# A vision tokenizer's second GELU: split into fp16 halves before the exchange between partitions instead of after it

## Chip, cores and metric

The kernel runs on one core of a Trainium2 chip. The metric is the device time of one execution in microseconds, the median of several runs; a lower time is better. The profile is of one further execution, with its own time.

## The reference, cut to what matters

The input is 16 images of 3 x 112 x 112. Each is cut into 49 patches of 16 x 16 pixels, so there are 784 patches, and every patch goes alone through a small convolutional tower. The parts that bear on the change are these.

```python
x = _conv2d(x, conv1_w, conv1_b)            # 3 -> 64 channels, 3x3, on a 16x16 patch
residual = x
x = gelu(group_norm(x, gn1))                # 32 groups of 2 channels
x = _conv2d(x, rconv1_w, rconv1_b)          # 64 -> 64
x = gelu(group_norm(x, gn2))                # the second GELU
x = residual + _conv2d(x, rconv2_w, rconv2_b)
x = _conv2d(x, proj_w, proj_b, stride=16)   # 64 x 256 values -> 192 per patch
```

Then follow position embeddings, two attention layers with layer norms and a mixture of eight experts on 784 tokens of 192 values.

## The kernel before

`tokenizer` computes the part above and `tower` what follows. Everything after the second GELU is linear, so `tokenizer` first folds the third convolution into the projection. The result is a weight of 64 channels x 256 pixels x 192 outputs. It stays in SBUF as `wc`, split into a high and a low fp16 part (fp32 values are kept as the sum of two fp16 values, high = the rounded value, low = the rest). Partition p of `wc` holds channel p mod 64; partitions 0 to 63 have the upper half of the patch's pixels and 64 to 127 the lower half.

The main stage goes over the patches in 98 octets (`OCTS`) of 8. A tile of an octet, as `g1` or `g2r`, has 128 partitions: channels of four patches in the upper 64, of the other four in the lower 64, with 256 pixels each. Seven octets make a group of 56 patches (`HG`), and there are 14 groups. The work of one octet n:

- TensorE: `conv1` (from the image rows `im2`, fetched three to four steps ahead by `load_im`), `conv2` of 27 taps and parts with 4 matmuls each, `average` (one small matmul that averages statistics over a group norm's two channels, placed inside conv2 before its ninth term), and a share of `product`, which multiplies the second GELU's values of a whole group by `wc`. A product has 64 pairs of pixels, some nine of them in each step, begun three steps after the group's last octet.
- VectorE: the statistics of both convolutions (`stats1`, `stats2`), `front` (sums up to `rs`), `middle` (`ms` and `vv`, after the average), `coefs` (scale and bias `gn`, after GpSimd's power), and `take`, which adds a finished product to `res`, twice in 14 steps.
- ScalarE: `gelu1`, `gelu2` (both read PSUM), `high1` and `high2`, which round a GELU's output to fp16.
- GpSimd: `power` (1/sqrt of the variance for the norms), `low1` and `low2`, which subtract the high part from the fp32 value.
- SP: `load_im` and `swap`.

The product needs partitions that hold pixel halves for all eight patches, while `gelu2` has patch halves with all pixels. `swap` exchanges them: four DMAs copy `g2r` (fp32) to `g2s`. Then `high2` and `low2` read `g2s` and write `g2_h` and `g2_l` with the pixel as the outer index and the patch inner, so that the stationary operand of one pixel, `g2_h[s][:, q, :]`, is 56 adjacent fp16 values.

All orders are written out by hand. Every engine has a step function (`pe_step`, `act_step`, `dve_step`, `pool_step`, `sp_step`), and `slots` runs it for 11 steps, then six passes of a loop of 14, then three steps. Engines meet only through counting semaphores: `p_gn` counts finished `coefs`, `p_g2` finished `gelu2`, `p_h2` and `p_l2` the two parts, `p_sw` the exchange, `p_acc` the finished products. `power(b)`, `middle(b)` and `coefs(b)` serve at once the first norm of octet b and the second norm of octet b - 3. In ScalarE's step n stand gelu1(n + 2), gelu2(n - 1), high1(n + 2), high2(n - 2). In GpSimd's step n stand power(n + 2), low1(n + 1), low2(n - 3), and between power and low1 it waits until `gn` is there.

Of the kernel before, what the change touches and what calls it, by code (L numbers as in the profile page):

```python
# [67 lines left out]
def tokenizer(nc, a, res, ident, expo, PS):  # L68


    with ExitStack() as ctx:
# [45 lines left out]
        g2s = sb("g2s", [128, 2, NBAT, HALF])  # L117
        g1_0, g1_1 = (g[:, :, :].rearrange("p a b -> p (a b)") for g in g1)
# [55 lines left out]
        p_sw = sem("p_sw")  # L174
# [49 lines left out]
        def _(sp):  # L224
# [66 lines left out]
            def sp_step(n, s, load=True):  # L291
                if load:
                    sp.wait_ge(p_c1, n * 2 + 6)
                    load_im(n + 4, s)
                if not isinstance(n, int) or n >= 1:
                    swap(n - 1, 1 - s)

            for n in range(-2, 2):
                sp_step(n, n % 2)
            with sp.Fori(1, 46) as i:  # L300
                for s in range(2):
                    sp_step(i * 2 + s, s)
            for n in range(92, OCTS + 1):
                sp_step(n, n % 2, load=n + 4 < OCTS)

        @block.tensor
        def _(pe):
# [134 lines left out]
            def product(G, s, pairs):  # L442

                if pairs[0] == 0:
                    pe.wait_ge(p_l2, G * GO + GO)
                    need(pe, p_take, G * 4)
                for i in pairs:
                    for h in range(2):
                        q, at = 2 * i + h, slice(CH * h, CH * h + HG)
                        pe.matmul(accp[at, 0:2 * E], g2_h[s][:, q, :], wc[:, q, :, :], start=(i == 0),  # L450
                                  stop=(i == HALF // 2 - 1), skip_group_check=True)
                    for h in range(2):
                        q, at = 2 * i + h, slice(CH * h, CH * h + HG)
                        mm = pe.matmul(accp[at, 0:E], g2_l[s][:, q, :], wc[:, q, 0, :], start=False,  # L454
# [4 lines left out]
            def pe_step(i, u):  # L459
# [8 lines left out]
                if ahead >= 0:  # L468
                    product(i * 2 + ahead, ahead % 2, pairs[:5])
# [13 lines left out]
            product(NHG - 1, 1, list(range(HALF // 2)))  # L483

        @block.scalar
        def _(act):
# [102 lines left out]
            def high2(n, s, gs, at, G):  # L589

                act.wait_ge(p_sw, n * 64 + 64)
                need(act, p_acc, G - 1)
                act.activation(g2_h[gs][:, :, at:at + NBAT], g2s[:, s].rearrange("p n q -> p q n"), ACT.Copy)\  # L593
                    .then_inc(p_h2, 1)

            def act_step(i, u):
# [8 lines left out]
                if u >= 2:  # L605
                    high2(n - 2, u % 2, (u - 2) // GO % 2, NBAT * ((u - 2) % GO), i * 2 + (u - 2) // GO)
# [5 lines left out]
            act_step(0, OCTS + 1)  # L612
# [206 lines left out]
        def _(pool):  # L819
# [21 lines left out]
            def low2(n, s, gs, at):  # L841

                pool.wait_ge(p_h2, n + 1)
                pool.tensor_tensor(g2_l[gs][:, :, at:at + NBAT], g2s[:, s].rearrange("p n q -> p q n"),  # L844
                                   g2_h[gs][:, :, at:at + NBAT], ALU.subtract).then_inc(p_l2, 1)

            def pool_step(i, u):
                n = i * 14 + u
                if u <= OCTS:
# [4 lines left out]
                if u >= 3:  # L854
# [624 lines left out]
```

## Time and profile before

| | |
|---|---|
| median of 3 runs | 1718.85 us (1715.54 to 1721.17) |
| profiled execution, its own time | 1715.65 us |
| its span | 1713.9 us |
| main stage, first to last first GELU | 297 to 1242 us |
| mean granted clock of TensorE | 0.924 |

The page of the profile gives each engine's busy time and share of the span:

```profile
PE 1486.2 (87%) x21235; PEld 937.4 (55%) x21235; DVE 906.6 (53%) x2789; ACT 889.3 (52%) x1488; POOL 655.0 (38%) x311
```

PE is TensorE's matmuls, PEld its weight loads (which lie beside matmuls), DVE VectorE, ACT ScalarE, POOL GpSimd, SPq the DMA queue of SP. Shares are over all stages. The exchange's DMAs are `g2s<-g2r`, the images' are `im<-x_dram`.

### The profile page before, as it was taken

What the parts mean: (1) busy time and instruction counts of PE and PEld (TensorE: products, weight loads), DVE (VectorE), ACT (ScalarE), POOL (GpSimd) and SP (SyncE); (2) the same over time, 40 slices, a digit from 0 to 9 for tenths busy, and PEclk for the clock granted to TensorE, in tenths of its full rate; (3) what the DMA queues carried; (4) which work ended last, traced back from release to release, by engine and by line L of the source; (5) the groups of instructions that cost most, each with busy time, mean ns of one, the idle gap of its engine ahead of it and who ended that gap; (6) DMA issues with size and microseconds to landing.
All of it is one profiled execution on the core that took longest, in us unless ns stands there. A gap on an engine that the chain in (4) does not pass through costs nothing. (4 is left out here: it accounts for less than half of the span.)

```text
span 1713.9 us, 52816 instructions
## 1 busy us (share of the span) xinstructions
PE 1486.2 (87%) x21235; PEld 937.4 (55%) x21235; DVE 906.6 (53%) x2789; ACT 889.3 (52%) x1488; POOL 655.0 (38%) x311
## 2 busy tenths in 40 slices
PE   2999758788998999899899899899977468699996
PEld 1778635344554555455455455455555346566664
DVE  7555431445565565455465455456530656576664
ACT  4444300466676676577577577577642213264442
POOL 3000000366665667567567567567651000000000
PEclk9999969889999999999999999999998668699997
DMA  4544560233434334344344344334325000011100
GB/s 106 177 127 119 151 132 10 69 90 94 102 102 110 83 101 109 83 104 105 85 102 106 85 103 105 91 99 102 93 50 137 3 28 2 2 46 38 55 1 15
DMA packets 138703, 142.33 MB, mean 83 GB/s; under 512 B 13367, under 2 KB 121023, under 8 KB 138464
## 3 DMA queue, kind: packets, MB, share of 16 engines
q1 hardware_dynamic: 137792, 136.31, 31.1%
q8 instruction: 156, 2.56, 0.6%
q10 hardware_dynamic: 704, 3.05, 0.6%
q14 instruction: 51, 0.42, 0.1%
HBM read 76.95 MB, written 11.89 MB: 52 GB/s over the span
## 5 line engine op out<-in xcount | busy, mean ns | idle before, releaser
L435 PE MATMUL bank<-imgs,r_h 64*64 64x480 f16 (+1 forms) x7056 | 455.5, 390 | 39.2 <-issue 39.2
L568 ACT ACTIVATE g<-bank,gn 128x256 f32<-128x256 f32 x392 | 189.1, 563 | 366.8 <-DVE gn L783 366.8
L832 POOL TENSOR_TENSOR vv<-vv,expo 128x8 f32<-128x8 f32 x101 | 165.3, 1636 | 529.2 <-DVE vv L770 529.2
L435 PEld LDWEIGHTS bank<-imgs,r_h 64*64 64x64 f16 x7056 | 211.2, 109 | 214.3 <-issue 76.4
L844 POOL TENSOR_TENSOR mid<-g2s,mid 128x1024 f16<-128x1024 f32 x98 | 264.4, 2698 | 5.3 <-ACT mid L593 3.8
L450 PE MATMUL bank<-big,mid 128*56 128x384 f16 x1792 | 236.7, 328 | 9.5 <-POOL mid L844 8.2
L838 POOL TENSOR_TENSOR imgs<-g,imgs 128x1024 f16<-128x1024 f32 x98 | 202.6, 2067 | 78.5 <-DVE gn L783 78.5
L454 PE MATMUL bank<-big,mid 128*56 128x192 f16 x1792 | 220.9, 247 | 0.0
L435 PE MATMUL bank<-imgs,r_l 64*64 64x480 f16 (+1 forms) x3528 | 207.9, 377 | 0.0
L593 ACT ACTIVATE mid<-g2s 128x1024 f16<-128x1024 f32 x98 | 198.0, 2020 | 3.1 <-DMA g2s<-g2r 3.1
L746 DVE BATCH_NORM_STATS2 stat<-bank 128x6 f32<-128x256 f32 x392 | 139.3, 417 | 108.4 <-PE bank L435 108.4
L578 ACT ACTIVATE g2r<-bank,gn 128x256 f32<-128x256 f32 x392 | 190.2, 584 | 11.1 <-DMA g2s<-g2r 11.1
L1216 POOL TENSOR_TENSOR ln_r<-ln_r,expo 112x7 f32<-112x7 f32 x4 | 5.9, 1479 | 395.5 <-DVE ln_r L1238 395.5
L351 PE MATMUL bank<-imgs,mid 64*64 64x512 f16 (+1 forms) x2592 | 146.6, 379 | 0.0
L435 PEld LDWEIGHTS bank<-imgs,r_l 64*64 64x64 f16 x3528 | 103.3, 107 | 78.1 <-issue 2.6
L739 DVE BATCH_NORM_STATS2 stat<-bank 128x6 f32<-128x256 f32 x392 | 137.8, 412 | 4.5 <-PE bank L408 4.4
L351 PEld LDWEIGHTS bank<-imgs,mid 64*64 64x64 f16 x2592 | 120.6, 107 | 23.6 <-issue 1.0
L450 PEld LDWEIGHTS bank<-big,mid 128*56 128x56 f16 x1792 | 98.9, 107 | 53.6 <-POOL mid L844 8.5
L779 DVE TENSOR_TENSOR gn<-vv,gamma 128x8 f32<-128x8 f32 x101 | 16.9, 167 | 180.4 <-POOL vv L832 180.4
L454 PEld LDWEIGHTS bank<-big,mid 128*56 128x56 f16 x1792 | 99.2, 107 | 17.1
L1092 PE MATMUL bank<-q_T,w1s 96*128 96x392 f16 x576 | 100.9, 333 | 8.3 <-DVE w2s L1317 6.6
L586 ACT ACTIVATE imgs<-g 128x1024 f16<-128x1024 f32 x98 | 107.2, 1093 | 0.1
(190 smaller groups left out, 1817.8 us busy)
## 6 DMA issues: line engine op xcount, KB each, us to landing
g2s<-g2r SPq DMA_DIRECT2D x392, 128.0 KB, 2.4
im<-x_dram SPq DMA_DIRECT2D x294, 134.7 KB
g<-in_proj SPq DMA_DIRECT2D x48, 256.0 KB, 3.7
w<-in_w SPq DMA_DIRECT2D x16, 576.0 KB, 5.3
z_dram<-mid SPq DMA_DIRECT2D x96, 68.3 KB
mid<-z_dram SPq DMA_DIRECT2D x6, 1093.5 KB, 11.0
x_dram<-big ACTq DMA_DIRECT2D x2, 1488.4 KB, 10.3
big<-in_x SPq DMA_DIRECT2D x3, 784.0 KB, 8.7
```

Source lines behind the costliest of these rows:

```text
L351: mm = pe.matmul(o[:, :, lo:hi, :], w[CH * r:CH * r + CH, t, :], img(s, part)[CH * r:CH * r + CH, :, 8 * h + lo + dy - 1:8 * h + hi + dy - ...
L435: mm = pe.matmul(o[:, :, lo:hi, :], w[CH * r:CH * r + CH, t, :], img(s, part)[CH * r:CH * r + CH, 2 * h:2 * h + 2, lo + dy - 1:hi + dy - 1 ...
L450: pe.matmul(accp[at, 0:2 * E], g2_h[s][:, q, :], wc[:, q, :, :], start=(i == 0), stop=(i == HALF // 2 - 1), skip_group_check=True)
L454: mm = pe.matmul(accp[at, 0:E], g2_l[s][:, q, :], wc[:, q, 0, :], start=False, stop=(i == HALF // 2 - 1), skip_group_check=True)
L568: op = act.activation(g1[s][:, k, :], c1p[k // 2][:, (k % 2) * PIX:(k % 2) * PIX + PIX], ACT.Gelu, bias=gn[s][:, 1, 0, k:k + 1], scale=gn[ ...
L578: op = act.activation(g2r[:, k, :], cab[s][k // 2][:, (k % 2) * PIX:(k % 2) * PIX + PIX], ACT.Gelu, bias=gn[1 - s][:, 1, 1, k:k + 1], scal ...
L593: act.activation(g2_h[gs][:, :, at:at + NBAT], g2s[:, s].rearrange("p n q -> p q n"), ACT.Copy)\
L739: op = dve.bn_stats(st[k][:, 0, n, :], c1p[n // 2][:, (n % 2) * PIX:(n % 2) * PIX + PIX])
L746: op = dve.bn_stats(st[k][:, 1, m, :], cab[1 - k][m // 2][:, (m % 2) * PIX:(m % 2) * PIX + PIX])
L832: pool.tensor_tensor(vv[:, 2], vv[:, 1], expo[:, 0:2 * QN].rearrange("p (l n) -> p l n", l=2), ALU.pow)\
L838: pool.tensor_tensor(inner(img(s, 1)), g1[s][:, :, :].rearrange("p n (r q) -> p n r q", q=P), inner(img(s, 0)), ALU.subtract).then_inc(p_i ...
L844: pool.tensor_tensor(g2_l[gs][:, :, at:at + NBAT], g2s[:, s].rearrange("p n q -> p q n"), g2_h[gs][:, :, at:at + NBAT], ALU.subtract).then ...
```

## The change

The second GELU is split before the exchange and not after it. `high2` and `low2` now read `g2r`, write flat into `g2p` (the old `g2s` memory, seen as two buffers of two fp16 parts), and `swap` copies both parts with eight DMAs, straight into `g2_h` and `g2_l`. There the patch is the outer index and the pixel the inner one, so the product's stationary operand `g2_h[s][:, :, q]` takes 56 values that lie 256 bytes apart. `high2` moves one step forward on ScalarE, `low2` moves one step forward on GpSimd and stands before `power` there. `swap` moves one step back, has a semaphore for each buffer, and waits for the product before last when a group begins. `gelu2` waits for `low2` of the octet before and no longer for the exchange, the product waits for the exchange and no longer for `low2`. SP's steps are written out with a loop of 14 in place of a loop of two.

```diff
-        g2_h = [mid[...].bitcast(F16).rearrange("p (q n) -> p q n", n=HG) for s in range(2)]
+        g2_h = [mid[...].bitcast(F16).rearrange("p (n q) -> p n q", n=HG) for s in range(2)]
+        g2p = g2s[:, :, :, :].rearrange("p s n q -> p (s n q)").bitcast(F16)\
+            .rearrange("p (s m n q) -> p s m n q", s=2, m=2, n=QN)
...
-            def swap(n, s):
-                need(sp, p_l2, n - 1)
-                sp.wait_ge(p_g2, n + 1)
-                for top in range(2):
-                    for h in range(2):
-                        sp.dma_start(g2s[CH * h:CH * h + CH, s, QN * top:QN * top + QN, :],
-                                     g2r[CH * top:CH * top + CH, :, HALF * h:HALF * h + HALF]).then_inc(p_sw, 16)
+            def swap(n, s, gs, at, G):
+                if at == 0:
+                    need(sp, p_acc, G - 1)
+                for m, dst, done in ((0, g2_h[gs], p_h2), (1, g2_l[gs], p_l2)):
+                    sp.wait_ge(done, n + 1)
+                    for top in range(2):
+                        for h in range(2):
+                            sp.dma_start(dst[CH * h:CH * h + CH, at + QN * top:at + QN * top + QN, :],
+                                         g2p[CH * top:CH * top + CH, s, m, :, HALF * h:HALF * h + HALF]).then_inc(p_sw[s], 16)
+            def sp_step(i, u):
+                n = i * 14 + u
+                if u + 4 < OCTS:
+                    sp.wait_ge(p_c1, n * 2 + 6)
+                    load_im(n + 4, u % 2)
+                if u >= 2:
+                    swap(n - 2, u % 2, (u - 2) // GO % 2, NBAT * ((u - 2) % GO), i * 2 + (u - 2) // GO)
...
-                        pe.matmul(accp[at, 0:2 * E], g2_h[s][:, q, :], wc[:, q, :, :], start=(i == 0),
+                        pe.matmul(accp[at, 0:2 * E], g2_h[s][:, :, q], wc[:, q, :, :], start=(i == 0),
...
             def gelu2(n, s):
                 act.wait_ge(p_gn, n + 4)
-                need(act, p_sw, n * 64)
+                need(act, p_l2, n)
...
-            def high2(n, s, gs, at, G):
-                act.wait_ge(p_sw, n * 64 + 64)
-                need(act, p_acc, G - 1)
-                act.activation(g2_h[gs][:, :, at:at + NBAT], g2s[:, s].rearrange("p n q -> p q n"), ACT.Copy)\
-                    .then_inc(p_h2, 1)
+            def high2(n, s, rounds):
+                act.wait_ge(p_g2, n + 1)
+                need(act, p_sw[s], rounds * 128)
+                act.activation(g2p[:, s, 0].rearrange("p n q -> p (n q)"), g2r_f, ACT.Copy).then_inc(p_h2, 1)
...
-                if u >= 2:
-                    high2(n - 2, u % 2, (u - 2) // GO % 2, NBAT * ((u - 2) % GO), i * 2 + (u - 2) // GO)
+                if 1 <= u <= OCTS:
+                    high2(n - 1, (u - 1) % 2, i * 7 + (u - 1) // 2)
...
-            def low2(n, s, gs, at):
+            def low2(n, s, rounds):
                 pool.wait_ge(p_h2, n + 1)
-                pool.tensor_tensor(g2_l[gs][:, :, at:at + NBAT], g2s[:, s].rearrange("p n q -> p q n"),
-                                   g2_h[gs][:, :, at:at + NBAT], ALU.subtract).then_inc(p_l2, 1)
+                need(pool, p_sw[s], rounds * 128)
+                pool.tensor_tensor(g2p[:, s, 1].rearrange("p n q -> p (n q)"), g2r_f,
+                                   g2p[:, s, 0].rearrange("p n q -> p (n q)"), ALU.subtract).then_inc(p_l2, 1)
             def pool_step(i, u):
                 n = i * 14 + u
+                if u >= 2:
+                    low2(n - 2, u % 2, i * 7 + (u - 2) // 2)
                 if u <= OCTS:
                     power(n + 2)
                     pool.wait_ge(p_gn, n + 3)
                 if 0 <= u + 1 < OCTS:
                     low1(n + 1, (u + 1) % 2)
-                if u >= 3:
-                    low2(n - 3, (u - 3) % 2, (u - 3) // GO % 2, NBAT * ((u - 3) % GO))
```

## Rows read from the trace of the kernel before

**Rows 1.** Windows, main stage: length, busy us of engines (instructions), PEclk, DMA share, GB/s

```profile
440.00:1235.00 795.00, 766.33 (x12296) 434.02 (x12290) 434.73 (x1599) 535.88 (x818) 519.82 (x246) 0.98 0.39 99
```

**Rows 2.** Timeline, ScalarE, one step: start us, length us, line, names [idle before]

```profile
800.27 1.93 ACT L568 ACTIVATE g<-bank,gn 128x256 f32<-128x256 f32 x4 [2.58 <-DVE gn L783]
...
803.87 1.09 ACT L586 ACTIVATE imgs<-g 128x1024 f16<-128x1024 f32 x1
804.82 2.01 ACT L593 ACTIVATE mid<-g2s 128x1024 f16<-128x1024 f32 x1
809.44 1.93 ACT L568 ACTIVATE g<-bank,gn 128x256 f32<-128x256 f32 x4 [2.60 <-DVE gn L783]
```

**Rows 3.** Timeline, GpSimd, the same step: low1, low2, power

```profile
800.31 2.07 POOL L838 TENSOR_TENSOR imgs<-g,imgs 128x1024 f16<-128x1024 f32 x1 [0.78 <-DVE gn L783]
802.34 2.69 POOL L844 TENSOR_TENSOR mid<-g2s,mid 128x1024 f16<-128x1024 f32 x1
807.07 1.64 POOL L832 TENSOR_TENSOR vv<-vv,expo 128x8 f32<-128x8 f32 x1 [2.04 <-DVE vv L770]
```

**Rows 4.** Timeline, VectorE, the same step: rr in `front`, then vv in `middle`

```profile
804.24 0.82 DVE L753 TENSOR_TENSOR rr<-stat,sbias 128x16 f32<-128x16 f32 x1
...
806.62 0.17 DVE L768 SCALAR_TENSOR_TENSOR vv<-ms 128x8 f32<-128x8 f32 x1
806.82 0.17 DVE L770 SCALAR_TENSOR_TENSOR vv<-vv,ms 128x8 f32<-128x8 f32 x1
```

**Rows 5.** Timeline, TensorE, the same step: weight loads, and two pairs' matmuls

```profile
801.34 0.11 PEld L408 LDWEIGHTS bank<-im,c_w 81*64 81x64 f16 x2 [0.41 <-ACT g L568]
...
802.07 0.33 PE L450 MATMUL bank<-big,mid 128*56 128x384 f16 x2
...
802.32 0.33 PE L450 MATMUL bank<-big,mid 128*56 128x384 f16 x2
...
804.10 1.46 PEld L435 LDWEIGHTS bank<-imgs,r_h 64*64 64x64 f16 x32 [0.23 <-issue]
805.98 0.30 PEld L416 LDWEIGHTS bank<-rs,avg 128*128 128x128 f32 x2 [0.41 <-DVE rs L761]
```

**Rows 6.** Timelines, rr at other places, and the low2 beside the second

```profile
336.83 0.17 DVE L753 TENSOR_TENSOR rr<-stat,sbias 128x16 f32<-128x16 f32 x1
...
1243.70 2.70 POOL L844 TENSOR_TENSOR mid<-g2s,mid 128x1024 f16<-128x1024 f32 x1
...
1244.29 2.14 DVE L753 TENSOR_TENSOR rr<-stat,sbias 128x16 f32<-128x16 f32 x1
```

**Rows 7.** Timeline, ScalarE: first GELU, the first, two around a jump, the last

```profile
297.18 1.93 ACT L568 ACTIVATE g<-bank,gn 128x256 f32<-128x256 f32 x4 [47.42 <-DVE gn L783]
...
544.65 1.93 ACT L568 ACTIVATE g<-bank,gn 128x256 f32<-128x256 f32 x4 [2.95 <-DVE gn L783]
561.83 1.93 ACT L568 ACTIVATE g<-bank,gn 128x256 f32<-128x256 f32 x4 [10.66 <-DVE gn L783]
...
1241.64 1.93 ACT L568 ACTIVATE g<-bank,gn 128x256 f32<-128x256 f32 x4 [3.10 <-DVE gn L783]
```

**Rows 8.** Timeline, end of the stage: the last swap's issues, the last product's first load

```profile
1269.51 2.58 SPq L288 DMA_DIRECT2D g2s<-g2r  x4
...
1278.63 0.12 PEld L450 LDWEIGHTS bank<-big,mid 128*56 128x56 f16 x2 [8.52 <-POOL mid L844]
```

**Rows 9.** Timelines of SP and TensorE, and a window's row as in rows 1

```profile
805.06 2.72 SPq L288 DMA_DIRECT2D g2s<-g2r  x4
808.08 2.79 SPq L266 DMA_DIRECT2D im<-x_dram  x3
...
336.68 3.29 PE L435 MATMUL bank<-imgs,r_h 64*64 64x512 f16 x32 [1.46 <-issue]
...
337.00:340.00 3.00, 3.00 (x33) 1.38 (x25) 0.53 (x4) 2.37 (x2) 0.00 (x0) 0.50 0.57 127
```

**Rows 10.** Timeline, GpSimd, before the main stage: a subtraction of 1792 values

```profile
33.97 3.50 POOL L827 TENSOR_TENSOR big<-big 112x1792 f16<-112x1792 f32 x1 [13.04 <-ACT big L495]
```

More of the change, by code:

```diff
@@ L173, in tokenizer @@
         p_g2 = sem("p_g2")
-        p_sw = sem("p_sw")
+        p_sw = [sem("p_sw0"), sem("p_sw1")]
         p_h2 = sem("p_h2")
@@ L280, in _ @@
                         .then_inc(v_in[c], 16)
-            def swap(n, s):
-                need(sp, p_l2, n - 1)
-                sp.wait_ge(p_g2, n + 1)
-                for top in range(2):
-                    for h in range(2):
-                        sp.dma_start(g2s[CH * h:CH * h + CH, s, QN * top:QN * top + QN, :],
-                                     g2r[CH * top:CH * top + CH, :, HALF * h:HALF * h + HALF]).then_inc(p_sw, 16)
-            def sp_step(n, s, load=True):
-                if load:
-                    sp.wait_ge(p_c1, n * 2 + 6)
[L294 to L304, printed above, removed]
+            def swap(n, s, gs, at, G):
[10 more added lines that the diff above has]
+                if u + 4 < OCTS:
+                    sp.wait_ge(p_c1, n * 2 + 6)
+                    load_im(n + 4, u % 2)
+                if u >= 2:
+                    swap(n - 2, u % 2, (u - 2) // GO % 2, NBAT * ((u - 2) % GO), i * 2 + (u - 2) // GO)
+            for u in range(-2, 0):
+                sp_step(0, u)
+            for u in range(11):
+                sp_step(0, u)
+            with sp.Fori(0, 5) as i:
+                for j in range(14):
+                    sp_step(i, 11 + j)
+            for u in range(81, OCTS + 2):
+                sp_step(0, u)
         @block.tensor
@@ L440, in _, with product @@
             QP = [0, 10, 19, 28, 37, 46, 55, 64]
-            def product(G, s, pairs):
+            def product(G, s, pairs, loads=()):
                 if pairs[0] == 0:
-                    pe.wait_ge(p_l2, G * GO + GO)
+                    for k, c in enumerate(loads):
+                        pe.wait_ge(p_sw[k], c * 128)
                     need(pe, p_take, G * 4)
@@ L468, in pe_step @@
                 if ahead >= 0:
-                    product(i * 2 + ahead, ahead % 2, pairs[:5])
+                    product(i * 2 + ahead, ahead % 2, pairs[:5], [i * 7 + (ahead * GO + GO + 1 - k) // 2 for k in range(2)])
                 if later:
@@ L482, in _ @@
             product(NHG - 2, 0, list(range(QP[4], QP[7])))
-            product(NHG - 1, 1, list(range(HALF // 2)))
+            product(NHG - 1, 1, list(range(HALF // 2)), [OCTS // 2, OCTS // 2])
         @block.scalar
@@ L859, in _ @@
             slots(pool, pool_step)
-            for u in range(OCTS, OCTS + 3):
+            for u in range(OCTS, OCTS + 2):
                 pool_step(0, u)
```

7 lines of the change are left out of this document (3 added, 4 removed).

## The prediction

> **What bounds the kernel now.** I read the windows first, then the timelines of one step engine by engine, then the intervals between steps. From 440 to 1235 us TensorE is busy 766 of 795 us at a clock of 0.98, ScalarE 536, GpSimd 520 [rows 1]. That looks like a kernel bound by TensorE alone. The timelines say more. One octet of patches takes 9.17 us: the first GELU starts at 800.27 and again at 809.44 [rows 2]. In it TensorE stops twice for 0.41 us: at the averaging matmul it waits for VectorE's rs, at conv1 for the first GELU [rows 5]. So TensorE and the normalisation chain are nearly equally long: average (805.98), vv (806.62 and 806.82), GpSimd's power (807.07 to 808.71), gn, first GELU at 809.44 [rows 2 to 5]. I count times within a step from the start of the first GELU, t = 0. Power starts at t = 6.80, and from its start to the next first GELU is 2.37.
>
> The reader should also see rr, a VectorE add of 16 elements that lasts 0.82 us [rows 4]. It begins at 804.24 while low2 runs on GpSimd, and ends at 805.06, 0.03 after low2 (802.34 + 2.69) [rows 3, 4]. At 1244.29 it lasts 2.14 us and again ends with low2 (1243.70 + 2.70 = 1246.40); at 336.83, with no low2 beside it, it lasts 0.17 [rows 6]. A VectorE add of two SBUF tensors waits for the whole GpSimd operation.
>
> **The change, part by part.**
>
> *high2 (ScalarE).* It now reads g2r and writes g2p flat, instead of scattering 1024 values with a stride. The nearest row is high1, same size, in rows of 16: 1.09, against 2.01 for high2 now [rows 2]. I take 1.07 (bounds 0.95, high1's start to the next start, and 2.01). It follows high1, starts at 803.87 + 0.95 = t 4.55 as now, and ends at t 5.62. It no longer waits for the swap.
>
> *low2 (GpSimd).* Also flat. The nearest row is low1, 1024 values, 2.07; low2 now takes 2.69 [rows 3]. The 1792-value subtraction takes 3.50 [rows 10], so (3.50 - 2.07)/768 = 1.86 ns a value, and the length follows the values, not the layout. I take 2.07, bounds 1.0 (half of it, with no row as low) and 2.69.
>
> *Its place.* This decides. Before, GpSimd's order was power(n+2), low1(n+1), low2(n-3): low2 worked on data long there, at t 2.07 to 4.76, in GpSimd's gap before power. Now pool_step(n) begins with low2(n-2), ahead of power(n+2), and it waits for high2(n-2), the last thing ScalarE does in the step before. Behind the waiting low2 stand power, low1 and everything that hangs on power: gn, both GELUs, high1, high2. That closes a ring in every step: first GELU, second GELU, high1, high2, low2, power, gn, next first GELU. The signal between engines costs 0.08 (806.82 + 0.17 to 807.07), so low2 runs from t 5.70 to 7.77. Power, ready at t 6.80 before, comes after it.
>
> *The lock.* Does VectorE's middle part (vv) come before low2? conv1 still waits for the first GELU (t 1.07), conv2 follows 2.76 later and 32 loads take 1.46 [rows 5], so the average can be at t 5.29, now without rr's wait, as no low2 runs at t 3.9. The first vv operation follows 0.64 after it (805.98 to 806.62), t 5.93: low2 has held GpSimd since 5.70. If the vv operations (two SBUF inputs) wait like rr, the first ends at 7.77 + 0.03, the second 0.20 later, and power starts 0.08 after that: 8.08. The step is then 8.08 + 2.37 = 10.45 us. If they do not wait, power follows low2 back to back (7.73), and the step is 10.10. Only rr, a tensor_tensor, shows the wait here; vv are scalar_tensor_tensor. I take 10.45, as the operands are of the same kind. The Trainium skill (SBUF — State Buffer, "SBUF: two separate sides") says that a VectorE operation with two SBUF inputs and a GpSimd operation exclude each other for the whole instruction, whichever starts first; by that rule the step is 10.45, without it 10.10.
>
> *The weights' stride (TensorE).* A pair of the product is two loads and two matmuls twice; pairs start every 0.25 us (802.07, 802.32) [rows 5]. Loads of 56 columns lie under the streams. No load in this trace has a stride, so it is unpriced. Lower end: nothing. Upper end by the nearest strided row, high2's 2.01 against 1.09: a load of 0.107 becomes 0.20. If two of four stay hidden, 0.40 a pair, +0.15 times 9.14 pairs = +1.4 us a step; if none, 0.79 a pair, +5.0 us. The average may be 1.84 us late (vv from 5.93 to 7.77) before it costs anything, so +1.4 is free in the ring and +5.0 costs 3.2 a step. I take nothing. The Trainium skill (SBUF — State Buffer, "Door 1: The DMA port swizzle") says that reads pay when each falls in another 16-byte line, which 256 bytes always do; that speaks for the +1.4 at least, and by it the last product (64 pairs, nothing beside it) alone would add 10 us.
>
> *The exchange (SP).* Eight DMAs a step of 64 partitions by four runs of 256 B, instead of four with runs of 512 B. Four issues take 2.72 us [rows 9], so SP issues 2 x 2.72 + 2.79 for the images = 8.23 us of a step of 10.45. load_im stands first in the step, the low half last. What waits for the exchange waits long after it: high2 of the same buffer about 12 us, the product some 19 us after its last octet. Every seventh step the first swap waits for the product before last to end (t about 3.8), some 8 us later than it would go; load_im behind it is then late by 6 us and has two steps of cover. Nothing, unless issues last over 0.95 us each. The second GELU now waits for low2 of the octet before, long over.
>
> *Sum.* Between the first and last first GELU, 297.18 to 1241.64, are 97 intervals [rows 7]: three before the first high2 (26.5 us), 68 of 9.17, 15 of mean 9.64 (where VectorE takes a product: it has spare time in the new ring), six of mean 10.64 held by TensorE's own issue, and five of mean 17.13 at the jump back of the loop, as 544.65 to 561.83. An interval longer than the ring is not lengthened: the jump stops TensorE, and the ring waits beside it. So 68 x (10.45 - 9.17) = 86.8, 15 x (10.45 - 9.64) = 12.1, together 98.9. At the end, swap, high2 and low2 take 9.1 us from issue to product (1269.51 to 1278.63) [rows 8]; new: high2 1.15, four issues 2.72, and then the swap, 9.1 - 2.0 - 2.7 - 0.1 = 4.3: 8.2, so -1.0. The profiled execution took 1715.65 (span 1713.9), 0.2% under the median 1718.85: 1715.65 + 98.9 - 1.0 = 1813.6. **I predict 1814 us**, 5.6% slower. ScalarE loses 0.94 x 98 = 92 us of work and GpSimd 61, and neither shows.
>
> **Rivals.**
> A. *A shorter ring*: no lock on vv, or low2 nearer 1.5 us. Steps of 10.1 give 69.8: 1784; of 9.9, 1768. For: no stt has been seen waiting. Against: rr, and 1.86 ns a value.
> B. *TensorE becomes the bound*, by strided loads or by its clock. The new ring leaves TensorE idle about 1.6 us at once; at 336.68, after an idle of 1.46, its 32 matmuls took 3.29 us, with the granted clock at 0.50 (the level of 1.2 GHz) [rows 9], so 1.6 of it would be saved at 2.4 GHz. One such fall costs TensorE about its slack. With the +1.4 of the loads it passes the slack by about 1.2: steps of 11.7 give 209, 1924. Loads all exposed: steps of 13.6, +378, and 35 in the last product: 2128.
> C. *The exchange becomes the bound*: with runs of half the size an issue lasting 1.1 us instead of 0.68 makes SP 11.6 us a step: about +200, 1914. The Trainium skill (DMA: Bandwidth & Descriptors, "Specifications") asks for 512 B or more in a transfer for full rate, which the new runs miss. Against: the number of runs in a DMA is unchanged, and transfers are far off the path.
> D. *Faster*: GpSimd's flat subtraction is so quick that the ring is shorter than TensorE. Without lock the ring is 8.03 + low2, so it needs low2 under 1.14 us; with lock under 0.8. At 1.0 and no lock the step is 9.03 and rr's wait of 0.65 is gone: 68 x 0.14 and as much again from the 15, some -15: 1700. Against: no 1024-value operation of GpSimd here is under 2.07.
> That the change does not do what it says I give no chance: the orders are in the code.
>
> **How the numbers follow.** Forecast 0.62 (1795 to 1835), A 0.15, B 0.12, C 0.03, D 0.08. The range goes from A's 1768 up to 1868, which is low2 as long as now (steps of 11.07, +153); outside it lie most of B, C and D, some 0.2. A difference of 0.3% (5 us) is what the measurement can tell. Slower holds the forecast, A, B and C: 0.92; D splits into 0.06 faster and 0.02 same.
>
> **What would show it.** First GELU starts 10.4 to 10.5 us apart, in a pattern with no longer interval where VectorE takes; low2 at once after high2, power 0.3 after low2; the first vv operation stretched to 1.9 us and rr down to 0.17; TensorE waiting at conv1 for the first GELU some 1.7 us a step; pairs still 0.25 us apart; jumps back still 17 us. Steps of 10.1 with vv at 0.17 would show A, pairs of 0.4 us B, a TensorE clock under 0.9 in the loop its other half. The forecast is wrong if power runs before low2's end, or if steps stay at 9.2.

## The result and the profile after

The changed kernel takes 1834.18 us (median of 4 runs, 1831.99 to 1836.8) against 1719.94 us for the kernel before on the same chip: ratio 1.067, 95% interval 1.0645 to 1.0694. The forecast was 1814 us with a range of 1768 to 1868. Sign, mechanism and range held; the time is 20 us over the forecast, and several steps of the reasoning were wrong without moving the forecast much. The profiled execution took 1834.79 us, span 1833.0.

The page of the changed kernel, first the busy times as in the table of before, then the costliest groups (busy us, mean ns of one | idle time before and what ended it), last the exchange's transfers (KB each, us to landing):

```profile
PE 1524.8 (83%) x21235; PEld 1030.9 (56%) x21235; DVE 952.3 (52%) x2789; ACT 801.4 (44%) x1488; POOL 606.8 (33%) x311
...
L851 POOL TENSOR_TENSOR g2s<-g2r,g2s 128x1024 f16<-128x1024 f32 x98 | 208.7, 2130 | 355.5 <-ACT g2s L601 347.6
...
L462 PEld LDWEIGHTS bank<-big,mid 128*56 128x56 f16 x1792 | 220.6, 228 | 0.9 <-issue 0.2
...
L458 PEld LDWEIGHTS bank<-big,mid 128*56 128x56 f16 x1792 | 198.8, 202 | 13.3 <-issue 7.4
...
mid<-g2s SPq DMA_DIRECT2D x784, 64.0 KB, 2.1
```

ScalarE does 88 us less work than before and GpSimd 48 less, and the kernel is slower: none of that work was what the step waited for. What the step waits for now is in the first group: `low2` waits 347.6 us in 98 octets, 3.5 us each, for the `high2` just made.

The window of the main stage, columns as in [rows 1]:

```profile
440.00:1335.00 895.00, 793.85 (x12220) 510.36 (x12210) 474.84 (x1586) 459.52 (x810) 476.10 (x244) 0.98 0.37 87
```

TensorE is busy 89% of it against 96% in [rows 1], at the same granted clock of 0.98: the new idle time did not lower the clock.

The timelines of one step and a bit, ScalarE, GpSimd, VectorE and TensorE's weight loads one after another, to be read beside [rows 2 to 5]; L576 is the first GELU, L586 the second, L601 `high2`, L851 `low2`, L838 `power`, L774 and L776 the two vv operations, L415 conv1, L458 and L462 the product, L442 conv2, L423 the average:

```profile
805.91 1.94 ACT L576 ACTIVATE g<-bank,gn 128x256 f32<-128x256 f32 x4 [4.88 <-DVE gn L789]
807.72 1.96 ACT L586 ACTIVATE g2r<-bank,gn 128x256 f32<-128x256 f32 x4
...
810.50 1.09 ACT L601 ACTIVATE g2s<-g2r 128x1024 f16<-128x1024 f32 x1
816.57 1.95 ACT L576 ACTIVATE g<-bank,gn 128x256 f32<-128x256 f32 x4 [4.97 <-DVE gn L789]
...
811.76 2.13 POOL L851 TENSOR_TENSOR g2s<-g2r,g2s 128x1024 f16<-128x1024 f32 x1 [3.72 <-ACT g2s L601]
814.19 1.64 POOL L838 TENSOR_TENSOR vv<-vv,expo 128x8 f32<-128x8 f32 x1 [0.30 <-DVE vv L776]
...
801.99 1.27 DVE L774 SCALAR_TENSOR_TENSOR vv<-ms 128x8 f32<-128x8 f32 x1
...
813.25 0.67 DVE L774 SCALAR_TENSOR_TENSOR vv<-ms 128x8 f32<-128x8 f32 x1
813.95 0.17 DVE L776 SCALAR_TENSOR_TENSOR vv<-vv,ms 128x8 f32<-128x8 f32 x1
...
806.98 0.11 PEld L415 LDWEIGHTS bank<-im,c_w 81*64 81x64 f16 x2 [1.51 <-ACT g L576]
...
808.07 0.22 PEld L458 LDWEIGHTS bank<-big,mid 128*56 128x56 f16 x2
...
808.36 0.22 PEld L458 LDWEIGHTS bank<-big,mid 128*56 128x56 f16 x2
...
810.74 1.45 PEld L442 LDWEIGHTS bank<-imgs,r_h 64*64 64x64 f16 x32
812.60 0.30 PEld L423 LDWEIGHTS bank<-rs,avg 128*128 128x128 f32 x2 [0.41 <-issue]
```

The ring can be read off: first GELU 805.91, `high2` 4.59 later and 1.09 long, `low2` at 811.76 for 2.13, vv stretched so that it ends at 813.92, 0.03 after `low2` (813.89), `power` at 814.19, next first GELU at 816.57. Together 4.59 + 1.09 + 0.17 + 2.13 + 0.03 + 0.03 + 0.17 + 0.07 + 2.38 = 10.66 us. TensorE waits 1.51 us for the first GELU, and its idle 0.41 us before the average is there although rs had ended at 811.07, 1.1 us before that idle began. The 0.17 us between `high2`'s end and `low2`'s start is 0.07 to 0.09 in about half of the octets and 0.16 to 0.19 in most others, mostly in turn (801.11, a step earlier, comes 0.08 after its `high2`); the steps of 10.54 and 10.64 us alternate with it. What sets it was not looked for.

Where the time went, by the starts of the first GELU: the 97 intervals are 1057.4 us long, before 944.5, so +113.0. Three of them make 25.1 us, 89 have a mean of 10.62, and five at the loop's jumps sum to 86.8 (before 85.7). The start of the stage is 2.1 us later (299.3 against 297.18 in [rows 7]), from the last first GELU to the tower it takes 64.2 us against 62.3, and 2.1 us lie after that: together the 119.1 us by which the spans differ. The first and the last of these three terms are no effect of the change that can be told from the spread between executions: over the 14 profiled kernels of this document the stage starts between 295.4 and 300.4 us, with 295.4 and 296.5 in two that have the change (e6, e3), and the tower, whose code is the same in all, varies by 4.4 us.

### The profile page after: what moved, and what is told of

Read it like the earlier page. It is cut to its first block and busy times, and to the rows that moved or that the text cites. A ratio compares the mean times of both kernels' runs of the same rounds, so it can differ in the third digit from the quotient of the medians.

```text
span 1833.0 us, 52858 instructions
## 1 busy us (share of the span) xinstructions
PE 1524.8 (83%) x21235; PEld 1030.9 (56%) x21235; DVE 952.3 (52%) x2789; ACT 801.4 (44%) x1488; POOL 606.8 (33%) x311
## 3 DMA queue, kind: packets, MB, share of 16 engines
q10 hardware_dynamic: 704, 3.05, 0.5%
## 5 line engine op out<-in xcount | busy, mean ns | idle before, releaser
L442 PE MATMUL bank<-imgs,r_h 64*64 64x480 f16 (+1 forms) x7056 | 454.2, 389 | 36.9 <-issue 36.9
L576 ACT ACTIVATE g<-bank,gn 128x256 f32<-128x256 f32 x392 | 190.5, 567 | 562.9 <-DVE gn L789 562.9
L851 POOL TENSOR_TENSOR g2s<-g2r,g2s 128x1024 f16<-128x1024 f32 x98 | 208.7, 2130 | 355.5 <-ACT g2s L601 347.6
L442 PEld LDWEIGHTS bank<-imgs,r_h 64*64 64x64 f16 x7056 | 203.7, 109 | 209.3 <-issue 55.4
L458 PE MATMUL bank<-big,mid 128*56 128x384 f16 x1792 | 271.8, 364 | 7.3 <-DMA mid<-g2s 6.0
L838 POOL TENSOR_TENSOR vv<-vv,expo 128x8 f32<-128x8 f32 x101 | 165.4, 1637 | 337.8 <-DVE vv L776 337.8
L462 PE MATMUL bank<-big,mid 128*56 128x192 f16 x1792 | 236.9, 247 | 0.0
L462 PEld LDWEIGHTS bank<-big,mid 128*56 128x56 f16 x1792 | 220.6, 228 | 0.9 <-issue 0.2
L442 PE MATMUL bank<-imgs,r_l 64*64 64x480 f16 (+1 forms) x3528 | 209.6, 379 | 0.0
L458 PEld LDWEIGHTS bank<-big,mid 128*56 128x56 f16 x1792 | 198.8, 202 | 13.3 <-issue 7.4
L586 ACT ACTIVATE g2r<-bank,gn 128x256 f32<-128x256 f32 x392 | 191.3, 587 | 14.8 <-DVE gn L789 14.8
L745 DVE BATCH_NORM_STATS2 stat<-bank 128x6 f32<-128x256 f32 x392 | 147.4, 420 | 61.4 <-PE bank L415 59.0
L415 PE MATMUL bank<-im,c_w 81*64 81x512 f16 x392 | 79.8, 399 | 96.5 <-ACT g L576 96.0
L752 DVE BATCH_NORM_STATS2 stat<-bank 128x6 f32<-128x256 f32 x392 | 139.3, 417 | 34.5 <-PE bank L442 31.6
L442 PEld LDWEIGHTS bank<-imgs,r_l 64*64 64x64 f16 x3528 | 103.9, 108 | 79.4 <-issue 5.1
L772 DVE COPY ms<-bank 128x16 f32<-128x16 f32 x101 | 17.6, 175 | 213.7 <-PE bank L423 213.7
L785 DVE TENSOR_TENSOR gn<-vv,gamma 128x8 f32<-128x8 f32 x101 | 16.9, 168 | 180.5 <-POOL vv L838 180.5
## 6 DMA issues: line engine op xcount, KB each, us to landing
mid<-z_dram SPq DMA_DIRECT2D x6, 1093.5 KB, 11.3
```

What stands on the lines that cost most here:

```text
L442: mm = pe.matmul(o[:, :, lo:hi, :], w[CH * r:CH * r + CH, t, :], img(s, part)[CH * r:CH * r + CH, 2 * h:2 * h + 2, lo + dy - 1:hi + dy - 1 ...
L458: pe.matmul(accp[at, 0:2 * E], g2_h[s][:, :, q], wc[:, q, :, :], start=(i == 0), stop=(i == HALF // 2 - 1), skip_group_check=True)
L462: mm = pe.matmul(accp[at, 0:E], g2_l[s][:, :, q], wc[:, q, 0, :], start=False, stop=(i == HALF // 2 - 1), skip_group_check=True)
L576: op = act.activation(g1[s][:, k, :], c1p[k // 2][:, (k % 2) * PIX:(k % 2) * PIX + PIX], ACT.Gelu, bias=gn[s][:, 1, 0, k:k + 1], scale=gn[ ...
L586: op = act.activation(g2r[:, k, :], cab[s][k // 2][:, (k % 2) * PIX:(k % 2) * PIX + PIX], ACT.Gelu, bias=gn[1 - s][:, 1, 1, k:k + 1], scal ...
L745: op = dve.bn_stats(st[k][:, 0, n, :], c1p[n // 2][:, (n % 2) * PIX:(n % 2) * PIX + PIX])
```

## Experiments

My theory for the change was the ring through `low2` with VectorE locked out, and for the kernel before a TensorE that is nearly always busy, with two small waits. Ratios below are to the kernel before, with the 95% interval.

### low2 at the end of GpSimd's step (e1)

```diff
             def pool_step(i, u):
                 n = i * 14 + u
-                if u >= 2:
-                    low2(n - 2, u % 2, i * 7 + (u - 2) // 2)
...
                     low1(n + 1, (u + 1) % 2)
+                if u >= 2:
+                    low2(n - 2, u % 2, i * 7 + (u - 2) // 2)
```

> The changed kernel with one edit: in GpSimd's step low2(n-2) stands after low1(n+1) and no longer ahead of power(n+2), so power never waits for the high2 that has just been made. Ring theory (first GELU, second GELU, high1, high2, low2, power, gn): the ring opens and steps fall from 10.6 us to what TensorE needs, 9.17 us plus the 0.04 us that each strided pair now takes, 9.14 x 0.04 = 0.37, so 9.54 us; 1720 + 89 x 0.37 + 3 for the last product = about 1756 us. low2 then runs beside rr at t 2.1 to 4.2, and the second GELU waits for it, which costs nothing. If strided loads or the eight DMAs made the time, it stays at 1834.

Measured: 2015.2 us, 1.173 (1.169 to 1.176). Far slower than the change, and a miss of 260 us. The timelines of ScalarE, GpSimd and TensorE's loads, and three windows:

```profile
813.47 1.96 ACT L576 ACTIVATE g<-bank,gn 128x256 f32<-128x256 f32 x4 [9.05 <-DVE gn L789]
817.81 1.93 ACT L586 ACTIVATE g2r<-bank,gn 128x256 f32<-128x256 f32 x4 [2.38 <-POOL g2s L851]
...
815.58 2.19 POOL L851 TENSOR_TENSOR g2s<-g2r,g2s 128x1024 f16<-128x1024 f32 x1
...
819.86 0.64 PEld L442 LDWEIGHTS bank<-imgs,r_h 64*64 64x64 f16 x16 [2.38 <-issue]
...
804.00:809.00 5.00, 2.94 (x29) 1.28 (x31) 0.00 (x0) 0.42 (x1) 0.00 (x0) 0.50 0.40 107
809.00:820.00 11.00, 8.81 (x133) 5.70 (x129) 4.78 (x19) 4.15 (x9) 5.90 (x3) 0.95 0.17 36
820.00:824.00 4.00, 4.00 (x42) 2.06 (x42) 0.38 (x3) 1.63 (x2) 0.00 (x0) 0.57 0.39 86
```

Two waits that I had not followed meet here. There is one `g2r`, so the second GELU waits until `low2` of the octet before has read it: 2.38 us. And conv2 starts at 819.86, right after the second GELU's end (817.81 + 1.93 = 819.74): the second GELU reads the PSUM bank that the next conv2 writes. So `low2` late is conv2 late, average late, power late: steps of 11.7 to 11.9 us, and 30 of the 97 intervals are that. Most are longer, up to 13.5, and the one shown takes 13.08: after the idle 2.38 us the granted clock is 0.57 from 820 to 824 us (0.50 is the level of 1.2 GHz, as in the window from 804 to 809 at the loop's jump before it), and conv2's first eight terms take 3.05 us to the average where the kernel before has 1.88. Such an idle time does not always bring the clock down: in the step from 899.73 TensorE idles 2.37 us, the clock is 1.00 from 906 to 911, and the step takes 11.75. The first gate is one that the change added ("`gelu2` waits for `low2`"), and I had put it down as "long over". The second was in the kernel before.

### low2 between the wait for gn and low1 (e8)

The order `power`, wait for `gn`, `low2`, `low1` keeps `low2` out of the way of `power` and of the norm, and nearest to the second GELU that waits for it.

```diff
             def pool_step(i, u):
                 n = i * 14 + u
-                if u >= 2:
-                    low2(n - 2, u % 2, i * 7 + (u - 2) // 2)
                 if u <= OCTS:
                     power(n + 2)
                     pool.wait_ge(p_gn, n + 3)
+                if u >= 2:
+                    low2(n - 2, u % 2, i * 7 + (u - 2) // 2)
```

> The changed kernel with one edit: GpSimd's step is power(n+2), the wait for gn, low2(n-2), low1(n+1). low2 then starts with the first GELU (t 0.05 to 2.2), so power is free of it, and the second GELU, which may not overwrite g2r before low2 has read it, waits only 0.4 us (in e1 it waited until t 4.3 and held back conv2's PSUM bank). Ring theory: steps fall to TensorE's own, 9.17 + 0.3 for the strided pairs as in e2, so about 1750 us with the right result. If the early split itself (high2 and low2 straight behind the second GELU, eight DMAs) cost time, it stays over 1800.

Measured: 1767.3 us, 1.031 (1.027 to 1.034), 17 us over what I expected. Against the kernel before on its own chip that is 50 us, where the change costs 114: the position of `low2` alone is thus worth some 64 us of the 114. Timelines of ScalarE, GpSimd and TensorE's loads:

```profile
815.32 1.93 ACT L576 ACTIVATE g<-bank,gn 128x256 f32<-128x256 f32 x4 [3.53 <-DVE gn L789]
817.64 1.94 ACT L586 ACTIVATE g2r<-bank,gn 128x256 f32<-128x256 f32 x4 [0.39 <-POOL g2s L851]
...
815.37 2.18 POOL L851 TENSOR_TENSOR g2s<-g2r,g2s 128x1024 f16<-128x1024 f32 x1 [0.78 <-DVE gn L789]
...
819.65 0.85 PEld L442 LDWEIGHTS bank<-imgs,r_h 64*64 64x64 f16 x20 [0.32 <-issue]
```

The second GELU ends at 819.58 and conv2 begins 0.07 later, 4.33 us after the first GELU; in [rows 2, 5] it is 804.10 - 800.27 = 3.83. The step is 9.68 us, and 9.68 - 4.33 = 5.35, where the kernel before has 9.17 - 3.83 = 5.34: from conv2's start to the next first GELU nothing changed.

### The strided read alone, and the adjacent read in the changed kernel (e2, e3)

```diff
 # e2, in the kernel before; e3 does the reverse in the changed kernel
+        r_h = [mid[:, (2 * s) * GB:(2 * s + 1) * GB].bitcast(F16).rearrange("p (n q) -> p n q", n=HG) for s in range(2)]
...
-                        pe.matmul(accp[at, 0:2 * E], g2_h[s][:, q, :], ...
+                        pe.matmul(accp[at, 0:2 * E], r_h[s][:, :, q], ...
```

> The kernel before with one edit: the product reads its stationary operands through the view with the patch outermost (56 values 256 bytes apart), while high2 and low2 write as before, so the product multiplies the wrong values. It has the stride alone, on a kernel without the new ring. If TensorE was the bound before, as the fixed 0.41 us ahead of the average in the changed kernel now suggests, each pair's 0.04 us goes through: steps of 9.54 us, about 1756 us. If the normalisation chain was the bound with slack on TensorE, it stays near 1720. If the stride is what made the changed kernel slow, about 1834.

> The changed kernel with one edit: the product reads its stationary operands through the old view (56 adjacent values), so it multiplies the wrong values; all else, with low2 ahead of power and eight DMAs, is as changed. Ring theory: TensorE has slack in the ring, so steps stay at 10.6 us and only the last product, 64 pairs with nothing beside them, gains 64 x 0.04 = 3 us: about 1831 us. Stride theory: it falls to near 1720.

Measured: e2 1748.9 us, 1.018 (1.015 to 1.021); e3 1829.5 us, 1.065 (1.062 to 1.068). In e2, TensorE's loads from conv1 on (L410), with the product's (L452, L456), to conv2 (L437):

```profile
801.57 0.11 PEld L410 LDWEIGHTS bank<-im,c_w 81*64 81x64 f16 x2 [0.41 <-ACT g L570]
801.60 0.21 PEld L452 LDWEIGHTS bank<-big,mid 128*56 128x56 f16 x2
...
802.28 0.21 PEld L452 LDWEIGHTS bank<-big,mid 128*56 128x56 f16 x2
802.37 0.24 PEld L456 LDWEIGHTS bank<-big,mid 128*56 128x56 f16 x2
802.56 0.21 PEld L452 LDWEIGHTS bank<-big,mid 128*56 128x56 f16 x2
...
804.65 1.45 PEld L437 LDWEIGHTS bank<-imgs,r_h 64*64 64x64 f16 x32
```

A load takes 0.21 to 0.24 us in these rows instead of 0.11, a pair starts every 0.28 us instead of 0.25, and conv2 comes 3.08 us after conv1 instead of 2.76. In the kernel before that is paid in full: steps of 9.47, +0.30, as conv2 starts 1.07 + 3.08 = 4.15 us after the first GELU in place of 3.83. In the changed kernel it lies in the slack of the ring: with e3 the steps stay (10.53 and 10.61 us), and the median is 5 us lower, or 2.5 when each is taken against the kernel before on its own chip, which the intervals (1.062 to 1.068, and 1.0645 to 1.0694) do not tell from nothing. The Trainium skill (SBUF — State Buffer, "Door 1: The DMA port swizzle") says that reads cost more when each value lies in another 16-byte line; with 256 bytes between values the loads did double here.

### No lock for vv (e4)

The two vv operations take one input from the PSUM bank, where `average` leaves it, instead of its copy `ms`; and the average waits for `vv` instead of the copy.

```diff
-                need(pe, p_avc, b)
+                need(pe, p_var, b)
...
-  dve.scalar_tensor_tensor(vv[:, 0], m, -1.0, m, ALU.mult, ALU.mult)
+  dve.scalar_tensor_tensor(vv[:, 0], sv[:, :, 0, :], -1.0, m, ALU.mult, ALU.mult)
...
-  dve.scalar_tensor_tensor(vv[:, 1], vv[:, 0], EPS * S * S, ms[:, :, 1, :], ALU.add, ALU.add)
+  dve.scalar_tensor_tensor(vv[:, 1], vv[:, 0], EPS * S * S, sv[:, :, 1, :], ALU.add, ALU.add)
```

> The changed kernel with one edit: the two vv operations of middle take one input each from PSUM instead of ms in SBUF, so they have one SBUF input and not two; the sum is the same. Lock theory: they no longer wait for low2 and are done at t 6.5, and power follows low2 back to back: steps of 10.66 - 0.31 - 0.04 = 10.3 us, 83 x 0.34 = 28 us less, about 1806 us, with the first vv operation at 0.17 us. If the wait of 0.7 to 1.3 us in the first vv operation had another cause, or cost nothing, it stays at 1834.

Measured: 1803.6 us, 1.052 (1.048 to 1.055); steps of 10.2 and 10.3. VectorE and GpSimd in one step:

```profile
805.53 0.17 DVE L775 SCALAR_TENSOR_TENSOR vv<-bank,ms 128x8 f32<-128x8 f32 x1
805.73 0.16 DVE L777 SCALAR_TENSOR_TENSOR vv<-vv,bank 128x8 f32<-128x8 f32 x1
805.81 0.93 DVE L779 TENSOR_TENSOR vv<-ms,nbias 128x8 f32<-128x8 f32 x1
...
804.59 2.13 POOL L852 TENSOR_TENSOR g2s<-g2r,g2s 128x1024 f16<-128x1024 f32 x1 [3.57 <-ACT g2s L601]
806.68 1.64 POOL L839 TENSOR_TENSOR vv<-vv,expo 128x8 f32<-128x8 f32 x1
```

With one input in PSUM, both vv operations run at full speed in the middle of `low2`; the next operation, two SBUF inputs, now takes the wait and ends at 806.74, 0.02 after `low2`. `power` follows `low2` back to back. So the lock is real, and it is worth 0.35 us a step, some 30 us in all; the rest of the ring stays. The Trainium skill (SBUF — State Buffer, "SBUF: two separate sides") states this exclusion for two SBUF inputs; the 0.17 us of the first two rows and the 0.93 us of the third agree with it.

### low2 between power and the wait for gn (e5)

```diff
-                if u >= 2:
-                    low2(n - 2, u % 2, i * 7 + (u - 2) // 2)
                 if u <= OCTS:
                     power(n + 2)
+                if u >= 2:
+                    low2(n - 2, u % 2, i * 7 + (u - 2) // 2)
+                if u <= OCTS:
                     pool.wait_ge(p_gn, n + 3)
```

> The changed kernel with one edit: low2(n-2) stands between power(n+2) and the wait for gn. It starts when power ends, just when VectorE wants its three gn operations, each with two SBUF inputs. Lock theory: the first of them waits for low2 (2.1 us), and the ring is average, vv, power, low2, gn, first GELU: 9.17 + 2.1 = 11.2 us a step, about 1890 us. Without a lock gn would follow power as now, low2 would be off every ring but through the second GELU, and the time would be near that of e8, 1750 to 1770.

Measured: 1946.0 us, 1.132 (1.128 to 1.137), of two runs. GpSimd and VectorE in a step of 11.28 us, then a window after a wait of TensorE of 2.23 us (columns as in [rows 1]):

```profile
709.65 2.13 POOL L851 TENSOR_TENSOR g2s<-g2r,g2s 128x1024 f16<-128x1024 f32 x1
...
709.82 1.98 DVE L785 TENSOR_TENSOR gn<-vv,gamma 128x8 f32<-128x8 f32 x1 [1.77 <-POOL vv L838]
...
492.70:497.00 4.30, 4.25 (x40) 3.36 (x40) 2.51 (x9) 4.30 (x8) 1.10 (x1) 0.67 0.28 59
```

The first gn operation, 16.9 / 101 = 0.17 us on the page of the changed kernel, lasts 1.98 here and ends with `low2` (0.02 us after): the lock again, on a tensor_tensor. 62 of the 97 intervals are 11.3 us as expected. The total was missed by 56 us because 17 more are 12.3 to 12.8, four are 13.4, and the five at the jumps over 20 instead of 17. In the one of 12.74 that I read, the window shows the clock: it was 0.67 through conv1 and the product, and conv2 came 5.4 us after the first GELU, where steps of 11.3 have 4.15. The wait alone does not bring the clock down: TensorE waits 2.2 us in nearly every step of this kernel, and in a step of 11.30 us the window behind such a wait is this:

```profile
803.00:807.30 4.30, 4.23 (x64) 3.58 (x68) 2.53 (x9) 4.30 (x9) 1.17 (x1) 1.00 0.32 63
```

### The exchange halved (e6)

```diff
-                for m, dst, done in ((0, g2_h[gs], p_h2), (1, g2_l[gs], p_l2)):
+                for m, dst, done in ((0, g2_h[gs], p_h2),):
```

> The changed kernel with the four DMAs of the low part left out (the product's second matmul takes the high part again, so the result is another; counts of the exchange's semaphores are halved). SP issues 7 DMAs a step instead of 11. Ring theory: nothing changes but the end, where the last product no longer waits for the low part's swap: 1828 to 1834 us. If the exchange were the bound, it falls by up to 100 us.

Measured: 1830.3 us, 1.067 (1.063 to 1.070), steps unchanged. The exchange is not the bound (rival C).

### What bounds the kernel before (e9, e10, e11, e12, e13)

e8 with the adjacent read (e9) should have been as fast as before by my reading, since both known costs were gone. It has the edits of e8 and e3 and no other.

> As e8, and the product reads 56 adjacent values through the old view, so it multiplies the wrong values. If the place of low2 and the stride of the loads are all that the change costs, this comes back to the kernel before: 1716 to 1720 us. What is left above that is the price of the eight DMAs, the longer loop of SP and the new waits.

Measured: 1755.2 us, 1.024 (1.020 to 1.027). Steps are 9.62 and 9.71. ScalarE's second GELU and TensorE's conv2:

```profile
813.04 1.93 ACT L588 ACTIVATE g2r<-bank,gn 128x256 f32<-128x256 f32 x4 [0.34 <-POOL g2s L853]
...
815.04 1.48 PEld L444 LDWEIGHTS bank<-imgs,r_h 64*64 64x64 f16 x32 [0.66 <-issue]
```

TensorE was idle for 0.66 us (0.23 in the kernel before) and began conv2 0.07 after the second GELU's end, and so it does, within 0.06 to 0.12, in every other step of this kernel except at jumps and in those where VectorE's take holds back the product: even a small delay of the second GELU goes straight into the step. So the second GELU, not TensorE, might also set the step of the kernel before. Four kernels made from the kernel before tested that. e10 computes half of `low2`, so that rr is not locked out:

```diff
-                pool.tensor_tensor(g2_l[gs][:, :, at:at + NBAT], g2s[:, s].rearrange("p n q -> p q n"), ...
+                pool.tensor_tensor(g2_l[gs][:, 0:64, at:at + NBAT], g2s[:, s, :, 0:64].rearrange("p n q -> p q n"), ...
```

> The kernel before with low2 subtracting only half of its values (the product's second matmul takes the high part), so low2 is over before VectorE's rr and rr's wait of 0.65 us is gone. The prediction read TensorE's 0.41 us ahead of the average as a wait for rr's chain; then steps lose up to 0.41 us: about 1682 us. If the 0.41 is TensorE's own (as in the changed kernel, where rs is done 1.5 us earlier and 0.41 is still there), nothing changes but some 1 us at the end: 1716 to 1719 us.

Measured: 1715.6 us, 0.999 (0.998 to 1.001). VectorE's rr and rs, and TensorE's average:

```profile
803.26 0.18 DVE L753 TENSOR_TENSOR rr<-stat,sbias 128x16 f32<-128x16 f32 x1
...
803.89 0.18 DVE L761 TENSOR_TENSOR rs<-rr 128x16 f32<-128x16 f32 x1
...
805.00 0.30 PEld L416 LDWEIGHTS bank<-rs,avg 128*128 128x128 f32 x2 [0.41 <-issue]
```

rr is down from 0.82 to 0.18, rs ends at 804.07, 0.52 us before the idle even begins, and the 0.41 us are still there. They are TensorE's own, and the label "<-DVE rs" in [rows 5] named what had come last, not what was waited for. The stretched rr cost nothing. The other 0.41 us of [rows 5], before conv1, is no sign of a wait for the first GELU either. It is 0.41 or 0.42 in nearly every step of e1, e2 and e8 to e13 too, whatever the step's length. And it stands in this row of e1, where conv1 begins 1.70 us after a first GELU and not 1.07:

```profile
840.88 0.11 PEld L415 LDWEIGHTS bank<-im,c_w 81*64 81x64 f16 x2 [0.41 <-issue]
```

Only idle time above it, as the 1.51 us in the changed kernel, shows TensorE waiting. So in the kernel before no wait of TensorE is shown in a plain step, while conv1 comes 1.07 us after the first GELU as in kernels where it does wait: the end of TensorE's own work and the first GELU fall together there too, and which of them holds conv1 is open.

e11 shortens the second GELU (128 of 256 pixels in its last quarter), e12 leaves out a part of the product, e13 does both:

```diff
+                    w = HALF if k == 3 and not (isinstance(n, int) and n == 0) else PIX
-                    op = act.activation(g2r[:, k, :], ...
+                    op = act.activation(g2r[:, k, 0:w], ...
...
-                    for h in range(2):
+                    for h in range(0 if i % 3 == 1 else 2):
                         q, at = 2 * i + h, slice(CH * h, CH * h + HG)
                         mm = pe.matmul(
```

> The kernel before; after the first octet the second GELU's fourth instruction takes only half of its patch's pixels (the rest keep old values), so the second GELU, and with it the release of conv2's PSUM bank, comes about 0.13 us earlier in each step. In e8 and e9 a second GELU that was 0.4 us late made the steps of TensorE 0.5 us longer, so the kernel before may be bound by the ring first GELU, second GELU, eight terms of conv2, average, power, and not by TensorE. If so: 84 x 0.13 = 11 us less, about 1706. If the product's end decides when conv2 starts: 1717, no change.

> The kernel before without the low part's two matmuls in every third pair of the product (64 pixels' worth of its result differs), which takes 3 x 0.08 = 0.24 us of TensorE's time from each step. If TensorE is the bound: 84 x 0.24 and 1.7 at the end, 22 us less, about 1695. If the second GELU's end gates conv2's start: no change but the end, about 1715.

> Both edits of e11 and e12 together. If one of the two gates alone, it gives no more than the better of them. If both end within 0.05 us of each other in the kernel before, neither alone gives anything and both together give 0.13 us a step, about 1705.

| | median us | ratio | step, us |
|---|---|---|---|
| e11, shorter second GELU | 1714.0 | 0.998 (0.996 to 0.999) | 9.16 |
| e12, shorter product | 1710.8 | 0.996 (0.995 to 0.998) | 9.18 |
| e13, both | 1705.05 | 0.992 (0.989 to 0.994) | 9.06 |

In e12, the second GELU and conv2's start:

```profile
808.66 1.95 ACT L578 ACTIVATE g2r<-bank,gn 128x256 f32<-128x256 f32 x4
...
810.68 0.42 PEld L435 LDWEIGHTS bank<-imgs,r_h 64*64 64x64 f16 x12 [0.47 <-issue]
```

TensorE is idle for 0.47 us, 0.24 more than in [rows 5], and still begins conv2 at 810.68, 0.07 after the second GELU's end at 810.61. One alone shortened leaves the step as it was; both together shorten it by 0.11. So in the kernel before, conv2 starts at the later of two ends that lie within some hundredths of a microsecond of each other: the product's and the second GELU's. (The 7 us that e12 gains lie elsewhere: seven steps with a take are 9.46 instead of 9.71, 1.8 us; the first 13 intervals are 3.3 us shorter and the jumps 1.6, and both of these vary as much between kernels whose edit does not touch them.) From conv2's start everything is fixed: eight terms and the 0.41 to the average 1.88, to vv 0.64, to power 0.45, to the next first GELU 2.37, together 5.34.

With that, one sum gives the steps that no `low2` ahead of `power`, no jump of the loop (and not the step before it, 0.35 longer) and no lowered clock makes longer, counted from the first GELU to conv2's start plus 5.34. The rows are the steps shown:

| kernel | conv2 starts after | gate | step by the sum | step measured |
|---|---|---|---|---|
| before | 3.83 | product and second GELU | 9.17 | 9.17 |
| e2 | 1.07 + 3.08 | product | 9.49 | 9.48 |
| e8 | 4.33 | second GELU, held by low2 | 9.67 | 9.68 |
| e9 | 4.27 | second GELU, held by low2 | 9.61 | 9.62 |
| e1 | 6.39 | second GELU, held by low1 and low2 | 11.73 | 13.08, at the lowered clock; 11.75 in the step from 899.73, with the same 6.39 |

## Why the prediction was right, and where not

**Right: the ring and its order.** `low2` ran at once after `high2`, 5.85 us into the step (forecast 5.70), `power` 0.30 after it, and the step became `low2`'s. e8, which changes only its position, takes some 64 us of the 114 away, so the cause is shown and not argued. TensorE's wait at conv1 was 1.51 us (forecast 1.7), and rr fell to 0.17 to 0.20 us as forecast.

**Right: the lock on vv.** Taken because vv has two SBUF inputs as rr has; the end 0.03 after `low2`, e4 and e5 show it. e4 also prices rival A's half: without it steps of 10.2 to 10.3 and 1804, where the rival said 10.1 and 1784.

**Mis-sized: the step, 10.62 instead of 10.45.** Of the 0.21 us in the step shown, 0.09 is the gap from `high2`'s end to `low2`'s start (0.17, where I took VectorE's 0.08), 0.06 `low2` (2.13 for 2.07), 0.04 `high2`'s start and 0.02 its length. Over all octets the gap has a mean of 0.12, as it is 0.08 in every other one, so the term itself was too small by 0.04 and `low2`'s by 0.06. Over 83 intervals 0.17 makes 14.1 us, two thirds of the whole error of 21.2 between the profiled 1834.79 and the sum's 1813.6. The claim that jumps stay at 17 us held (mean 17.4). "No longer interval" did not quite: seven are 10.95 to 11.0, and six of them stand just ahead of a jump or of the loop's end; in the one that I read, gn came 0.35 us later after `power`.

**Wrong sign, small: the end.** Forecast -1.0, measured +1.9: the way to the last product gave 0.5 of the 1.0 (36.5 us from the last first GELU to the last product, before 37.0), and the last product, 64 pairs with nothing beside them, took 20.0 us instead of 17.7, for which I had taken nothing. The start, +2.1, and 2.1 behind the stage had no term, and needed none: they lie within the spread of executions given above.

**Wrong: pairs still 0.25 us apart.** They start 0.286 apart (808.07 to 808.36), between my bounds of 0.25 and 0.40. "Nothing in the ring" held, because slack covered it; e3 gives back 5 us at most, and e2 shows what it costs where there is none: 31 us.

**Wrong: the 0.41 us before the average as a wait for rs.** From it followed that the average can be at t 5.29 and the slack of 1.84. Measured, in the step with vv at 801.99, the average stands 6.0 us in: 0.41 that never goes, 0.32 of strided loads. vv was stretched to 1.27 there (1.22 to 1.35 in most steps) and to 0.67 where VectorE takes a product and the product waits for it, not 1.9. So the slack was 1.1 and 0.5 us: the term "free" was nearer to its end than I wrote. Rival D's "rr's wait of 0.65 gone" was worth nothing either, by e10. The prediction's other small wait, TensorE at conv1 for the first GELU, is in doubt as well, as said under e10.

**Wrong, unseen: the second gate.** I called the second GELU's wait for `low2` "long over", which is true in the changed order alone, and never asked what the second GELU holds. It holds conv2's bank. This did not touch the forecast, in which `low2` comes so early; it made the expectations of e1 and e9 wrong.

**Rivals.** B's loads were half right (dearer, hidden); its clock did not come: TensorE was idle 1.5 us a step and the granted clock stayed 0.98. It came in e5 and e1, in part of the steps with idle times of 2.2 us and more; what tells these steps from the others is open. C is out by e6. D failed on its own condition: `low2` took 2.13, not 1.14 (and its terms, 68 x 0.14 twice and 1.0 at the end, give 1696, not 1700).

**What stays open.** No version with the early split beats the kernel before: e8, the best with the right result, is 3% slower, and e9, where conv2 follows the second GELU's end, puts 2.4 of that down to the second GELU behind `low2`. A second `g2r` would remove this wait, and was not tried. With the strided read left, such a kernel would still be about 1.8% slower, an estimate from e2.

## What to carry to other kernels

Ask of an operation that is moved not only what it waits for, but what stands behind it in its queue and how soon after its input it would run: work taken at leisure on old data became a link of the ring when it was put first and fed with data just made. Two engines' ends that fall together hide each other: shortening one shows nothing, and only the step's anatomy, or both shortened at once, shows the pair. A label of what ended an idle time is a guess when that idle time is the same in every step; check whether its releaser had been done earlier.

## What the runs showed of the hardware

- A weight load of 56 fp16 values 256 bytes apart takes 0.20 to 0.23 us (means on the page of the changed kernel) against 0.11 for adjacent ones; under two streams a pair of pixels grows only from 0.25 to 0.286 us.
- Before the 128 x 128 fp32 load of the average TensorE is idle 0.41 us in every kernel read here, whatever its input's time, and 0.76 in steps at a lowered clock (e1, 0.57).
- An idle time of TensorE of 2.2 to 2.4 us was followed by a granted clock of 0.57 and 0.67 in some steps and of 1.00 in others of the same kernel (e1, e5).
- The exclusion of VectorE and GpSimd falls on scalar_tensor_tensor and tensor_tensor alike, if both inputs are in SBUF, and not if one is in PSUM (0.17 us in the middle of a `low2`).
- Copies between partitions in runs of 256 B cost less than I feared: 2.1 us to land for 64 KB (2.4 for 128 KB before), and an issue of 0.67 us (0.68).
